# Second attention of a two-layer transformer block: float32 scores on four row groups, made twice, instead of transposed probabilities

### What does this kernel compute?

```python
def attention_fwd(x, wq, wk, wv, wo, n_heads=32):
    B, T, C = x.shape
    hd = C // n_heads
    xq = (x @ wq.T).reshape(B, T, n_heads, hd)
    xk = (x @ wk.T).reshape(B, T, n_heads, hd)
    xv = (x @ wv.T).reshape(B, T, n_heads, hd)
    xq = rotary_pos_emb(xq)
    xk = rotary_pos_emb(xk)
    scores = jnp.einsum('bqhd,bkhd->bhqk', xq, xk) * hd ** (-0.5)
    scores = jnp.where(causal[None, None], scores, NEG_INF)
    probs = jax.nn.softmax(scores.astype(jnp.float32), axis=-1)
    out = jnp.einsum('bhqk,bkhd->bqhd', probs, xv).reshape(B, T, C)
    return out @ wo.T
```

### Which lines change?

- The second attention is one loop over 16 groups of four heads (`FOURS`), 8 of each batch. q and k are written by the projections with a stride of 32 features per head (`PAD`), so that four heads fill 128 partitions when they are turned; each head has its own row group of 32 rows, of which 16 are used.
- The scores are made twice, in plain float32. First with queries on the partitions (`score`): only their masked maxima are used, by a VectorE operation that adds the mask (`shade`), takes the minimum of the negated scores and leaves it in column 17 of q (negated maximum). That q is then turned again (`q_m`), against a k whose 17th column is 1. The second scores (`flipped`), with keys on the partitions and 17 rows deep, thus have the maximum subtracted already; ScalarE takes exponentials of two heads at a time, GpSimd sets the part of the diagonal blocks above the diagonal to 0, and TensorE multiplies with v as before.
- Both families of scores share six PSUM banks, four at a time; the seventh is for all turns, the eighth for the output.
- In the projections, GpSimd fills the padding of q (0) and k (1) after it has split all weights; several buffers are placed in q, k, v and y, and the rings of raw weights are longer.

```diff
 def layer1_projections(nc, g, weights, rope1):
         chunks = Weights(nc, ctx, g, "p1", [(weights[c * KT + k], w[0][:, c, k, :], w[1][:, c, k, :])
-                                            for c in range(3) for k in range(KT)], 4)
+                                            for c in range(3) for k in range(KT)], 3 * KT,
+                         raw=g.k1[:, 0:6, :].rearrange("p t (a n) -> p (t a) n", n=512))
...
             chunks.pool(pool, range(3 * KT))
+            pool.wait_ge(chunks.split, 3 * KT)
+            for x, one in ((g.q1, 0.0), (g.k1, 1.0)):
+                rest = x[:, :, :].rearrange("p t (h s) -> p (t h) s", s=PAD)[:, :, HD1:]
+                pool.memset(rest, one).then_inc(s_["padded"], 1)
             pool.wait_ge(norm.split_lo, B * KT)
+            pool.wait_ge(s_["padded"], 2)
...
-def layer1_attention(nc, g, b):
+def layer1_attention(nc, g):
...
+        HG = P // PAD
+        PER_B = H1 // HG
+        FOURS = B * PER_B
+        S_PARTS = ((0, 1), (2,), (3,))
+        T_PARTS = ((0,), (1, 3), (2,))
+        S_COL = (0, P, 0, 0)
+        T_COL = (0, 0, 0, 3 * P)
+        T_WIDE = (T, T, 2 * P)
...
+        FIRST_BANK = {("S", 0): 0, ("T", 0): 4, ("S", 1): 2, ("T", 1): 0, ("S", 2): 4, ("T", 2): 2}
+
+        def bank(kind, part, i):
+            return (FIRST_BANK[kind, part] + i) % 6
...
+            def score(n, part):
+                if part == 0:
+                    pe.wait_ge(s_["q_taken"], n + 1)
+                    pe.wait_ge(s_["k_taken"], n + 1)
+                emptied("S", n, part)
+                for u in S_PARTS[part]:
+                    for i in range(HG):
+                        mm = pe.matmul(g.wide[:, bank("S", part, i), S_COL[u]:S_COL[u] + (u + 1) * P],
+                                       q_t[rows(i, HD1), n % 2, u * P:(u + 1) * P],
+                                       k_t[rows(i, HD1), n % 3, 0:(u + 1) * P], start=True, stop=True)
                 mm.then_inc(s_["scores"], 1)
...
+            def flipped(n, part):
+                if part == 0:
+                    pe.wait_ge(s_["m_taken"], n + 1)
+                emptied("T", n, part)
+                for j in T_PARTS[part]:
+                    for i in range(HG):
+                        mm = pe.matmul(g.wide[:, bank("T", part, i), T_COL[j]:T_COL[j] + T - j * P],
+                                       k_t[rows(i, HD1 + 1), n % 3, j * P:(j + 1) * P],
+                                       q_m[rows(i, HD1 + 1), n % 2, j * P:], start=True, stop=True)
+                mm.then_inc(s_["flipped"], 1)
...
+            for p in range(-2, FOURS + 1):
+                here, nxt, after, old = 0 <= p < FOURS, 0 <= p + 1 < FOURS, p + 2 < FOURS, 0 <= p - 1
+                if nxt:
+                    score(p + 1, 0)
+                if here:
+                    flipped(p, 0)
+                if old:
+                    values(p - 1, 2, True)
+                if nxt:
+                    score(p + 1, 1)
+                if here:
+                    flipped(p, 1)
+                if old:
+                    bank_left(p - 1, 0, min(p + 2, FOURS), min(p + 1, FOURS))
+                    back(p - 1)
+                if here:
+                    values(p, 0, False)
+                if after:
+                    bank_left(p, 0, p + 2, p + 1)
+                    turn(g.q1, p + 2, "q_turned")
+                if nxt:
+                    score(p + 1, 2)
+                if here:
+                    flipped(p, 2)
+                    values(p, 1, False)
+                    values(p, 3, False)
+                if after:
+                    bank_left(0, p + 3, 0, 0)
+                    turn(g.k1, p + 2, "k_turned")
+                if nxt:
+                    pe.wait_ge(s_["maxed"], max_count["S", p + 1, 2, 1])
+                    bank_left(p, p + 3 if after else 0, p + 3 if after else 0, 0)
+                    turn(g.q1, p + 1, "m_turned")
...
+            def exponential(n, part):
...
+                for half in range(2):
+                    a = bank("T", part, 2 * half)
+                    act.activation(probs[:, n % 2, 2 * half:2 * half + 2, P_PART[part]:P_PART[part] + T_WIDE[part]],
+                                   g.wide[:, a:a + 2, 0:T_WIDE[part]], ACT.Exp).then_inc(s_["exped"], 1)
...
+            def maxima(n, part):
+                dve.wait_ge(s_["scores"], n * len(S_PARTS) + part + 1)
+                for half in range(2):
+                    for i in (2 * half, 2 * half + 1):
+                        for u in S_PARTS[part]:
+                            w = (u + 1) * P
+                            at = (n % PER_B * HG + i) * PAD + HD1
+                            unmasked = g.wide[:, bank("S", part, i), S_COL[u]:S_COL[u] + w]
+                            dve.tensor_tensor_reduce(out=unmasked, in0=unmasked, in1=g.shade[:, TT * P - w:], scale=-1.0,
+                                                     scalar=-NEG, op0=ALU.add, op1=ALU.min,
+                                                     accum_out=g.q1[:, tile(n, u), at:at + 1])\
+                               .then_inc(s_["maxed"], 1)
...
+        @block.gpsimd
+        def _(pool):
+            for n in range(FOURS):
+                for c, j in enumerate((0, 1, 3, 2)):
+                    part = (0, 1, 2, 1)[j]
+                    pool.wait_ge(s_["exped"], (n * len(T_PARTS) + part + 1) * 2)
+                    diagonal = probs[:, n % 2, :, P_COL[j]:P_COL[j] + P]
+                    pool.affine_select(out=diagonal, in_=diagonal, compare_op=ALU.is_ge, fill=0.0, base=0,
+                                       pattern=[[0, HG], [1, P]], channel_multiplier=-1).then_inc(s_["chosen"], 1)
```

More of the change, by code:

```diff
@@ L209, with __init__ @@
 class GateRows:
-    def __init__(self, nc, ctx, g, name, gate, whichs, banks):
+    def __init__(self, nc, ctx, g, name, gate, whichs, banks, out=None):
         self.g, self.gate, self.banks, self.whichs = g, gate, banks, whichs
-        self.out = ctx.enter_context(nc.sbuf_tensor(f"{name}_out", [P, len(whichs), B, D], F32))
+        self.out = ctx.enter_context(nc.sbuf_tensor(f"{name}_out", [P, len(whichs), B, D], F32)) if out is None else out
         self.rows, self.rows_out = (g.sem(f"{name}_{n}") for n in ("rows", "rows_out"))
@@ L1192, in _ @@
             chunks.pool(pool, range(3 * KT))
+            pool.wait_ge(chunks.split, 3 * KT)
+            for x, one in ((g.q1, 0.0), (g.k1, 1.0)):
+                rest = x[:, :, :].rearrange("p t (h s) -> p (t h) s", s=PAD)[:, :, HD1:]
+                pool.memset(rest, one).then_inc(s_["padded"], 1)
             pool.wait_ge(norm.split_lo, B * KT)
-            pair = lambda x: x.rearrange("p (i two) -> p i two", two=2)
+            pool.wait_ge(s_["padded"], 2)
+            pair = lambda x: x.rearrange("p (h i two) -> p h i two", h=H1, two=2)
             for n, (t, c) in enumerate(rotated):
-                dst = pair((g.q1 if c == 0 else g.k1)[:, t, :])
+                dst = (g.q1 if c == 0 else g.k1)[:, t, :].rearrange("p (h s) -> p h s", s=PAD)[:, :, 0:HD1]\
+                    .rearrange("p h (i two) -> p h i two", two=2)
                 cos, sin = pair(by_cos[:, n % 2, :]), pair(by_sin[:, n % 2, :])
@@ L1254, in _ @@
                    .then_inc(freed[n % 4], 1)
-def layer1_attention(nc, g, b):
+def layer1_attention(nc, g):
     with ExitStack() as ctx:
         g.sem = semaphores(nc, ctx)
[L1261 to L1273, removed]
+        sb = lambda n, s, t=F32: ctx.enter_context(nc.sbuf_tensor(f"a1_{n}", s, t))
+        sem = lambda n: g.sem(f"a1_{n}")
+        HG = P // PAD
[5 more added lines that the diff above has]
+        T_COL = (0, 0, 0, 3 * P)
+        P_COL = (0, T, 2 * T, T + 3 * P)
+        T_WIDE = (T, T, 2 * P)
+        P_PART = (0, T, 2 * T)
+        q_t = sb("q_t", [P, 2, T])
+        q_m = sb("q_m", [P, 2, T])
+        k_t = sb("k_t", [P, 3, T])
+        probs = sb("probs", [P, 2, HG, 2 * T + 2 * P])
@@ L1274, in layer1_attention @@
         out_t = sb("out_t", [P, TT, P])
[L1275 to L1278, removed]
+        rsum = sb("rsum", [P, 2, TT, HG])
+        names = ("q_turned", "k_turned", "m_turned", "q_taken", "k_taken", "m_taken", "scores", "maxed", "flipped", "exped",
+                 "chosen", "pv", "out_t", "back", "rsummed", "normed")
@@ L1279, in layer1_attention @@
         s_ = {n: sem(n) for n in names}
[L1280 to L1288, removed]
@@ L1289, in layer1_attention @@
-        PER = {"a": 2, "v": 4}
-        block = ctx.enter_context(nc.Block())
[L1293 to L1307, removed]
+        turn_bank, out_bank = g.bank[6], g.bank[7]
@@ new lines, in layer1_attention, with consumed @@
+        FIRST_BANK = {("S", 0): 0, ("T", 0): 4, ("S", 1): 2, ("T", 1): 0, ("S", 2): 4, ("T", 2): 2}
+        def bank(kind, part, i):
+            return (FIRST_BANK[kind, part] + i) % 6
+        max_count, n_max = {}, 0
+        for n in range(FOURS):
+            for part, us in enumerate(S_PARTS):
+                for half in range(2):
```

(212 more changed lines are left out.)

59 lines of the change are left out of this document (20 added, 39 removed).

### What does the profiler show before the change?

One profiled execution on the slowest core, in us unless ns is written; L12 is line 12 of the kernel. 1 busy time (PEld: TensorE's weight loads), 2 busy tenths in 40 slices (PEclk: granted clock), 3 DMA queues, 4 the chain that ended last, 5 costly groups with the idle time before them and its releaser, 6 DMA issues. The chain is left out here.

```text
span 1842.6 us, 24696 instructions
## 1 busy us (share of the span) xinstructions
PE 1596.8 (87%) x8344; PEld 1227.6 (67%) x8344; DVE 1093.5 (59%) x2287; ACT 892.8 (48%) x1940; POOL 490.8 (27%) x407
## 2 busy tenths in 40 slices
PE   6799999999999999987479999996697887788858
PEld 1587788878877887775348888855575445444647
DVE  5566666666666666664644545446527666666344
ACT  2476667666766666664212222211416555555141
POOL 0653425343434334230212213112630000000350
PEclk9899999999999999999569999998798999899879
DMA  5210101010101001000122212200100000000011
GB/s 186 88 44 9 47 1 49 15 41 12 41 24 35 18 12 41 1 1 1 47 70 63 91 51 74 80 17 23 46 1 1 1 1 1 1 1 1 23 63 46
DMA packets 34704, 63.16 MB, mean 34 GB/s; under 512 B 4621, under 2 KB 4621, under 8 KB 34595
## 3 DMA queue, kind: packets, MB, share of 16 engines
q1 hardware_dynamic: 33875, 61.70, 10.8%
q10 hardware_dynamic: 720, 0.06, 0.0%
HBM read 59.64 MB, written 2.11 MB: 34 GB/s over the span
## 5 line engine op out<-in xcount | busy, mean ns | idle before, releaser
L544 POOL TENSOR_TENSOR a_turned<-a_by_cos,a_by_sin 128x512 f32<-128x512 f32 x80 | 103.1, 1289 | 406.4 <-DVE a_by_sin L726 406.4
L684 ACT ACTIVATE a_probs<-a_probs,a_negmax 128x128 f32<-128x128 f32 (+3 forms) x256 | 143.1, 559 | 126.3 <-DVE a_negmax L743 125.1
L1428 ACT ACTIVATE a_stack_probs<-banks,a_negmax 128x128 f32<-128x128 f32 (+3 forms) x256 | 120.8, 524 | 114.6 <-DVE a_negmax L1480 114.0
L743 DVE CUSTOM_DVE_ANT_0 a_probs<-banks,shade 128x128 f32<-128x128 f32 (+3 forms) x256 | 124.5, 486 | 72.9 <-PE banks L96 69.4
L1347 PE MATMUL banks<-ident,a_stack_probs 128*128 128x128 f32 x640 | 105.4, 292 | 50.7 <-ACT a_stack_probs L1428 25.0
L692 ACT ACTIVATE a_probs<-a_probs,a_rsum 128x128 f32<-128x128 f32 (+3 forms) x256 | 140.8, 550 | 0.0
L1480 DVE TENSOR_REDUCE a_negmax<-banks 128x2 f32<-128x256 f32 (+3 forms) x128 | 105.2, 822 | 60.0 <-PE banks L1336 58.9
L936 POOL TENSOR_TENSOR e_w_lo<-e_raw,e_w_hi 128x512 fp32r<-128x512 f32 x54 | 72.2, 1357 | 248.7 <-ACT e_w_hi L930 248.7
L759 DVE TENSOR_TENSOR a_pt_lo<-banks,a_pt_hi 128x512 fp32r<-128x512 f32 x160 | 105.3, 682 | 33.8 <-ACT a_pt_hi L699 32.8
L726 DVE TENSOR_TENSOR a_by_sin<-a_plain,a_table 64x512 f32<-64x512 f32 x160 | 119.2, 745 | 2.2
L94 PE MATMUL banks<-a_wo_hi,a_o_hi 128*128 128x512 f32 x256 | 107.1, 418 | 15.0 <-issue 15.0
(11 more groups left out here) (264 smaller groups left out, 4306.8 us busy)
## 6 DMA issues: line engine op xcount, KB each, us to landing
a_raw<-in_chunks SPq DMA_DIRECT2D x72, 256.0 KB, 2.7
e_raw<-in_expert_chunks SPq DMA_DIRECT2D x54, 256.0 KB, 2.8
m_wmod<-in_wmod SPq DMA_DIRECT2D x6, 1024.0 KB, 12.9
m_wmod<-in_wmod SPq DMA_DIRECT2D x24, 256.0 KB, 3.7
p_raw<-in_l_chunks SPq DMA_DIRECT2D x12, 256.0 KB, 2.9
x_first<-in_x SPq DMA_DIRECT2D x8, 256.0 KB, 7.2
a_raw<-in_wv_chunks SPq DMA_DIRECT2D x8, 256.0 KB, 2.6
x<-in_x SPq DMA_DIRECT2D x8, 256.0 KB, 4.7
```

The source lines that it names most:

```text
L684: act.activation(p_, p_, ACT.Exp, scale=-1.0, bias=negmax[:, n % ring:n % ring + 1], accum_out=rowsum[:, n % ring:n % ring + 1]).then_inc( ...
L743: dve.tensor_tensor_reduce(out=probs[:, unit % 2, h, 0:w], in0=score_banks[n % 3][:, 0:w], in1=g.shade[:, TT * P - w:], scale=-1.0, scalar ...
L1428: act.activation(probs[:, s % 2 * 2 + i, row[u]:row[u] + (u + 1) * P], score_banks[:, n % 2 * 2 + i, 0:(u + 1) * P], ACT.Exp, bias=negmax[ ...
```

### How long did it take before?

| | |
|---|---|
| time before, median of 3 runs | 1845.21 us (1844.31 to 1846.64) |
| profiled execution, its own time | 1844.38 us |
| span of the profile | 1842.6 us |
| mean granted TensorE clock | 0.939 |
| TensorE matmul busy | 1596.8 us (87%) |
| TensorE weight loads busy | 1227.6 us (67%) |
| VectorE busy | 1093.5 us (59%) |
| ScalarE busy | 892.8 us (48%) |
| GpSimd busy | 490.8 us (27%) |

### Did it help?

Run time went up by 3.5%.

The change made the kernel slower: 1910.84 us (median of 4 runs, 1908.69 to 1912.0) against 1845.93 us (median of 4 runs of the kernel before), a ratio of 1.0349 with a 95% interval of 1.0331 to 1.0367. The prediction was 1,772 us, with 1,725 to 1,832 as the range.

What follows compares the result with a forecast made beforehand. The prediction took the second attention to be bound by hand-overs, 21.1 us per group, with no engine full. It summed 1,845 - 86 (attention 252 instead of 338) + 13 (padding 8, clock 5) = 1,772 us, range 1,725 to 1,832.

Steps and rivals of the forecast that it cites:

- Row groups run together: Score matmuls of the second attention: four heads on four row groups were taken to overlap, at 0.7 to 1.3 us per step.
- The strongest way to the other side: Second attention: float32 weight loads or row-group matmuls run in turn, over 22 us per group, kernel about 1,875 us; slower 0.11.
- a lower clock on a waiting TensorE: Allowance added to the forecast time for TensorE's clock falling while it waits: 5 us.
- six score steps: Six matmul steps on the chain round one group of four heads in the second attention, 6.0 us.
- the 338 it set out from: Time of the old second attention that the change acts on: 338 us, expected to become 252, 86 less.
- The chain at full clock: Chain round one group of four heads in the second attention: 15 us, so 240 us for sixteen groups.
- the maxima of the first halves: VectorE's maxima on the chain round one group, 4.6 us.
- exponentials, hand-overs and the values: Chain round one group: exponentials of the first halves 3.1 us, hand-overs and the values queued between 1.3 us.
- The padding of q and k: GpSimd's filling of the padding and its wait for all weights delay the projections by about 8 us.
- VectorE was predicted at 168 us: VectorE's work in the second attention: 10.5 us per group, 9.1 of it for 16 maxima, 168 us in all.

### Why the kernel became slower, and why the prediction was wrong

The prediction was that the change would save 73 us, because the second attention waits on hand-overs and a shorter chain replaces them. It became 65 us slower (1,910.8 against 1,845.9 us).

**The main cause: TensorE runs the second attention mostly at 1.2 instead of 2.4 GHz.** Its granted clock in that stage fell from 0.92 to 0.57, with a busy share that hardly moved (79 and 75%). The score matmuls use 16 or 17 of the 32 rows of each row group. Using all 32 rows, with zeros of q in those added and nothing else changed, brought the clock to 0.85 and the kernel to 1,822.6 us, 0.9891 of before. With full 128x128 turns put into TensorE's idle gaps as well, the loop, but for its first groups, ran at a clock of 1.00 and the kernel took 1,802.0 us, 0.9755 of before. In that kernel a group of four heads took 16.6 us, in the changed kernel 24.0, and the stage took 280 instead of 389 us, although work had been added to it.

**Row groups run together: right.** The prediction took four heads on four row groups to overlap as the values do on column groups, at 0.7 to 1.3 us per step. Eight records of 512 columns (four heads) took 1.07 us to the next start at 2.4 GHz and 2.02 us at 1.2. The Trainium skill, in "TensorEngine Tiling (Array Packing)", section Key Properties, says that different tiles can load weights and multiply in parallel; these times agree. The strongest way to the other side named in the prediction, row groups one after another with 1,875 us, did not happen: that its time lies nearer to the measured one is luck. Its own sum doesn't come out either, since 22 us per group give about 1,884 us, and no row gives its 2.5 us per step.

**The cost of the clock: the step that failed.** The prediction kept 5 us for "a lower clock on a waiting TensorE", a figure for which it gave no working. The clock cost 108 us in the attention (389 us against the 280 of the kernel with 32 rows and full turns). The stage before had a clock of 0.92, and the sum priced every step at the full clock, as if the new work would keep it. But the kernel before spent much of its TensorE time on full turns (40 of 128x128 for the probabilities per group); the change took those away and put narrow matmuls in their place. That the turns held the clock up in the kernel before is argued from the runs on the changed kernel, and was not tried on the kernel before. A rival with this mechanism was missing. In the trace of the kernel before, the eight records of the values took 1.84 us at 1.2 GHz (from 1477.02 us on) and 0.99 at 2.4. Had the prediction doubled its six score steps, 6.0 us, a group would have come to 21 us and the stage to 348, against the 338 it set out from: the sign would have been open.

**What holds the clock down** is not the idle time alone, and not the busy share. Idle gaps filled with 17-row matmuls on two of the four row groups left the clock at 0.59 with TensorE busy 86% of the stage (1,899.9 us). The same gaps filled with full turns raised it, but only in stretches (0.66, 1,876.7 us). Gaps unchanged but 32 rows in use gave 0.85 (1,822.6 us); the rows added held zeros of q, so rows count that change no result. All 32 rows in the first scores alone gave 17 of the 88 us. The time between the matmuls counts as well: with maxima over 16 columns only, and so less waiting, the clock was 0.76 at 16 and 17 rows (1,809.8 us in a single run, in which the shorter maxima also shorten the chain). All this fits one reading, that it matters how much of the array works over time; no run shows the measure itself. The Trainium skill, in "TensorE: Matmul & The Clock Gate", part 1, says that the clock gate follows how busy TensorE has recently been. By busy time this kernel doesn't bear it out: 86% busy came with 0.59 and 67% busy with 0.85. The 67% is in part a result of the higher clock, at which the same matmuls are shorter; but with the same matmuls and the same waits only the kernel with all rows in use left the lower clock for long. The measurements decide: the rows in use have to be counted too.

**The chain at full clock: nearly right.** Predicted were 15 us per group; measured were 16.6 with the clock at 1.00, so 25 us too little over 16 groups. The six score steps took 5.6 us (6.0 predicted). From the end of a step of the first scores to the start of the second scores behind it, where the maxima of the first halves lie, passed 4.5 us in three places (4.6 predicted). For exponentials, hand-overs and the values the prediction had 3.1 + 1.3 = 4.4 us; values and turns on TensorE took 5.0 us and two waits for ScalarE 1.5. TensorE waited for the exponentials only 0.7 us in a group, so for the most part they ran beside its queue; what the sum had left out is that queue, the turns and most of the values.

So the 139 us between 1,772 and 1,911 are, by the profiled executions, 103 for the clock (108 less the 5 kept) and 28 for the stage at the higher clock (280 against 252 us); some 6 more come from the 338 us taken for the old stage, which by itself took 332.

**Elsewhere.** The padding of q and k was predicted at 8 us. GpSimd's two fills took 3.5 us each, TensorE then waited 7.1 us once, and the projections end 7.4 us later, of which 1.1 us are from earlier stages: nearly right. VectorE was predicted at 168 us and was busy 142. The prediction added the record of the maximum to the one that reads it (83 ns in the first attention, 143 here), but the two overlap: maxima of 512 columns start 0.65 us apart, and the 16 of a group take about 7.2 us where 9.1 were predicted. It is not full, so this shows only in the waits above.

What stays open: the exact measure by which the chip grants the clock, and whether unused columns (the values use 17 of each 32) count as unused rows do; that was not tried.

### What carries over to other kernels?

When a change replaces full-array work on TensorE by narrow tiles, ask for the granted clock of the stage after it, not only for its busy share, and work the chain out at both clocks. If the rows of a row group are padded anyway, let the matmul use them all: here zeros in 15 or 16 more rows cost no time (a step of 512 columns has 1.14 us at 2.4 GHz with and without them) and gave 88 us. Where TensorE waits on another engine for a moment, full-array work that nobody needs can be faster than idling (1,822.6 to 1,802.0 us here with all rows in use, 1,910.8 to 1,876.7 us without).

### What was not expected of the hardware?

- Of two kernels with the same matmuls, columns and waits, the one with 32 rows per row group had a clock of 0.85 in its attention and the one with 16 and 17 rows 0.57.
- With full turns in the gaps and 16 or 17 rows in the scores, TensorE stood at 0.57 in a 50 us window in which it was busy 88%.
- In that same kernel the clock tips over: some groups took 16.6 us and others 23.8 us in one execution, with the same instructions.
